# Second attention with the next octet's latents turned at the end of the present one, and routed rows scattered by token from GpSimd

## The diff under test

The first part takes the normalisation, the transposes and the copies of latents out of the octet's start. Those of octet 0 stand ahead of the loop. Those of the next octet stand at the end of the present one: normalisations on VectorE in units 30, 31, 33 and 35, two groups of transposes as fillers at units 32 and 34 ("T" 0 and 1), the other two behind the pipeline and ahead of the last projection. The loop runs over three octets; the fourth is written out behind it, without these steps.

The second part gives the table's unused slots rows of their own: the table is filled from a DRAM input `spare` with numbers from 4096 on, and the scattered numbers are now the token number for the first pick and 2048 more for the second. What is read back is `dest_of`, the row of `y_rows` to which a slot's result goes; `tok_of` is worked out from it. In the routed loop GpSimd scatters each result tile to `y_rows` by `dest_of`, behind the gather of the tile eight on, in place of SyncE's stores. `y_rows` then holds the rows of first picks in order of tokens, behind them the second picks', behind them the padding's. In the tail SyncE issues 32 plain loads of 256 KB, two per tile of X, into the place of the routed experts' weights (`wr`), with no buffer used twice, and then the stores.

```diff
-        uses = [("T", k) for k in range(OT_TILES)] + [("K", k) for k in range(2 * HC)] + [("V", b) for b in range(OB - 4)]
+        uses = [("K", k) for k in range(2 * HC)] + [("V", b) for b in range(OB - 4)]
...
+        fill |= {UNITS: ("T", 0), UNITS + 2: ("T", 1)}
+        uses += [fill[u] for u in sorted(fill)] + [("T", 2), ("T", 3), ("Y", KV - 1, OT_TILES - 1)]
...
+            def turn_next(o, k):
+                pe.wait_ge(xn_ready, o * OT_TILES + (OT_TILES + k + 1))
+                turn(k, big(o, ("T", k)))
...
+                if not isinstance(o, int):
+                    turn_next(o, 2)
+                    turn_next(o, 3)
                 project(o, KV - 1, OT_TILES - 1)
+
+            for k in range(OT_TILES):
+                pe.wait_ge(xn_ready, k + 1)
+                pe.wait_ge(big_free[k % 2], k // 2 + 1)
+                turn(k, big_ps[k % 2])
+            with pe.Fori(0, OCTETS - 1) as o:
+                octet(o)
+            octet(OCTETS - 1)
...
+                    if not isinstance(o, int) and u in (UNITS - 2, UNITS - 1, UNITS + 1, UNITS + 3):
+                        normal_next(o, (UNITS - 2, UNITS - 1, UNITS + 1, UNITS + 3).index(u))
                     if u >= 4:
...
-            sp.wait_ge(ones_ready, 1)
-            sp.dma_start(table.rearrange("(i p) o -> i (p o)", p=P), tab_sb[:]).then_inc(zeroed, 16)
+            sp.dma_start(table.rearrange("(i p) o -> i (p o)", p=P), spare).then_inc(filled, 16)
...
-                    V.tensor_copy(tok_of[:], tab_ps).then_inc(tok_ready, 1)
+                    own.mark(V.tensor_copy(dest_of[:], tab_ps))
+                    own.done(V.tensor_scalar(above, tab_ps, float(T * P), float(T * P), ALU.is_ge, ALU.mult))
+                    own.done(V.tensor_tensor(above, tab_ps, above, ALU.subtract))
+                    V.tensor_scalar(tok_of[:], above, float(T * P - 1), None, ALU.min).then_inc(tok_ready, 1)
...
-            with sp.Fori(0, MAX_TILES // 4) as r:
-                for s in range(4):
-                    sp.wait_ge(y_ready, r * 4 + s + 1)
-                    sp.dma_start(y_rows[bass.ds((r * 4 + s) * P, P), :], y_sb[:, s, :]).then_inc(y_out[s], 16)
+            for s in range(4):
+                sp.wait_ge(y_out[s], 16 * (MAX_TILES // 4))
+            sp.wait_ge(down_done, MAX_TILES)
+            for n in range(TILES):
+                for k in range(2):
+                    sp.dma_start(back[:, k, n, :], y_rows[(k * TILES + n) * P:(k * TILES + n + 1) * P, :]).then_inc(backed[n], 16)
...
+            def scatter(m):
+                pool.wait_ge(y_ready, m + 1)
+                nc.gpsimd.indirect_dma_start(y_rows, bass.IndirectOffsetOnAxis(ap=dest_of[:, m:m + 1], axis=0),
+                                             y_sb[:, m % 4, :], None).then_inc(y_out[m % 4], 16)
+
+            for i in range(DEEP, MAX_TILES + DEEP):
+                if i < MAX_TILES:
+                    pool.wait_ge(turned, i - DEEP + 1)
...
+                if i >= 2 * DEEP:
+                    scatter(i - 2 * DEEP)
+            for m in range(MAX_TILES - DEEP, MAX_TILES):
+                scatter(m)
```

More of the change, by code:

```diff
@@ L916, in take_queries, with octet @@
                                      scale=HD1 ** -0.5).then_inc(free, 1)
[L918 to L921, removed]
+            def octet(o):
                 for k in range(2 * HC):
@@ L952, in big, with turn @@
             def big(o, use):
-                n = at[use]
+                n = place(o, use)
                 pe.wait_ge(big_free[n % 2], o * (USES // 2) + (n // 2 + 1))
                 return big_ps[n % 2]
+            def turn(k, ps):
+                for c in range(CH):
+                    last = nc.tensor.transpose(ps[:, c * P:(c + 1) * P], xn[:, k % 2, c * P:(c + 1) * P], ident[:, :])
+                last.then_inc(big_done, 1)
+            def turn_next(o, k):
+                pe.wait_ge(xn_ready, o * OT_TILES + (OT_TILES + k + 1))
+                turn(k, big(o, ("T", k)))
             def values(o, b):
@@ L1053, in add, with normal_next, octet @@
                 nc.vector.scalar_tensor_tensor(row, ps[:, :], tg[:, 2:3], row, ALU.mult, ALU.add).then_inc(free, 1)
[L1055 to L1063, removed]
+            def normal_next(o, k):
+                if k >= 2:
+                    dve.wait_ge(big_done, o * USES + place(o, ("T", k - 2)) + 1)
+                t = o * OT_TILES + (OT_TILES + k)
+                nc.vector.tensor_scalar(xn[:, k % 2, :], X[:, bass.ds(t, 1), :].rearrange("p o d -> p (o d)"),
+                                        mv[:, bass.ds(t, 1), 0:1].rearrange("p o d -> p (o d)"),
+                                        rstd[:, bass.ds(t, 1)], ALU.subtract, ALU.mult).then_inc(xn_ready, 1)
+            def octet(o):
                 for b in range(OB - 4):
@@ L1100, in _ @@
                                                 X[:, bass.ds(t, 1), :].rearrange("p o d -> p (o d)")))
-                own.leave(OCTETS)
+            for k in range(OT_TILES):
+                if k >= 2:
+                    dve.wait_ge(big_done, k - 1)
+                normalise(nc, xn[:, k % 2, :], X, k, mv, rstd).then_inc(xn_ready, 1)
+            with dve.Fori(0, OCTETS - 1) as o:
+                own.enter(o, UNITS + OT_TILES)
+                octet(o)
+                own.leave(OCTETS - 1)
+            octet(OCTETS - 1)
             own.wait()
@@ L1462, in _, with routed @@
             own.wait()
-def routed(nc, X, out, ident, wr, te, slot_of, tok_of, gs, xn_rows, y_rows, b_sb, b_here, xg, gathered, w_sb):
+def routed(nc, X, out, ident, wr, te, slot_of, tok_of, dest_of, gs, xn_rows, y_rows, b_sb, b_here, xg, gathered, w_sb):
     stack = ExitStack()
```

102 lines of the change are left out of this document (55 added, 47 removed).

## The computation

```python
hidden = concatenate([context, latents], axis=1)          # latents: layernorm(x)
q = latents @ Wq.T; k = hidden @ Wk.T; v = hidden @ Wv.T  # 16 query heads, 4 key heads, 96 wide
out = softmax(q k^T / sqrt(96)) v;  x = x + tanh(g) * (out @ Wo.T)
...
gate = the two best of 16 scores per token                 # within the two best of four groups
y = sum over experts of gate * ((silu(xt @ w1 + b1) * (xt @ w2 + b2)) @ w3 + b3)
z = silu(xt @ sw1 + sb1) * (xt @ sw2 + sb2) @ sw3 + sb3    # shared expert
x = x + tanh(g) * (y + z)
```

## Where the time went without the edit

| | |
|---|---|
| median of 3 runs | 1468.84 us |
| lowest and highest | 1461.23 and 1471.04 us |
| the profiled execution | 1461.87 us |
| its span, first to last instruction | 1460.1 us |
| mean granted TensorE clock | 0.957 of full speed |
| second attention | 434 to 1134 us |
| routing and shared expert | 1135 to 1250 us |
| routed experts | 1250 to 1406 us |
| tail | 1406 to 1460 us |

### Its profile

One profiled execution on the slowest core, in us unless ns is written; L12 is line 12 of the kernel. 1 busy time (PEld: TensorE's weight loads), 2 busy tenths in 40 slices (PEclk: granted clock), 3 DMA queues, 4 the chain that ended last, 5 costly groups with the idle time before them and its releaser, 6 DMA issues. The chain is left out here.

```text
span 1460.1 us, 18857 instructions
## 1 busy us (share of the span) xinstructions
PE 1271.2 (87%) x5837; PEld 642.7 (44%) x5838; DVE 803.4 (55%) x1767; ACT 428.4 (29%) x1176; POOL 302.9 (21%) x194
## 2 busy tenths in 40 slices
PE   5588999899689999799997999989999889899940
PEld 1122222222355555445553455535555434677730
DVE  6888788997590357504573146722567662222225
ACT  6202412110122334223342234422432400244420
POOL 2655476662000000000000000000000044232336
PEclk9799999999899999999999999999999999999985
DMA  6000000000530100001000010000000831455648
GB/s 215 1 1 1 30 1 1 1 1 1 220 100 1 29 1 1 1 0 29 0 0 0 0 29 0 0 0 0 0 0 0 319 144 29 155 168 167 168 145 264
DMA packets 44975, 81.12 MB, mean 56 GB/s; under 512 B 21392, under 2 KB 22128, under 8 KB 44400
## 3 DMA queue, kind: packets, MB, share of 16 engines
q1 hardware_dynamic: 37200, 59.36, 11.4%
q0 software_dynamic: 7424, 21.00, 5.3%
q10 hardware_dynamic: 288, 0.00, 0.0%
HBM read 59.33 MB, written 21.01 MB: 55 GB/s over the span
## 5 line engine op out<-in xcount | busy, mean ns | idle before, releaser
L1217 POOL DMA_INDIRECT table<-ids,slot_of x32 | 31.1, 971 | 852.7 <-DVE slot_of L1443 843.3
L978 PE MATMUL big_ps<-wo_sb,ot 128*128 128x512 f32 x384 | 176.2, 594 | 7.6 <-DVE ot L1092 7.6
L969 PE MATMUL big_ps<-ht,wq_sb 128*128 128x512 f32 x384 | 171.4, 592 | 0.0
L935 ACT ACTIVATE probs<-s_ps,npeak 128x128 f32<-128x128 f32 x256 | 91.8, 363 | 269.7 <-PE p_ps L1025 233.0
L581 DVE TENSOR_TENSOR prod<-ring_ps,v_c 128x1024 f32<-128x1024 f32 x128 | 151.5, 1215 | 24.4 <-PE ring_ps L441 24.1
L245 POOL TENSOR_TENSOR prod<-q_p,k_c 128x2048 f32<-128x2048 f32 (+1 forms) x32 | 117.8, 3716 | 61.7 <-ACT q_p L303 61.7
L400 PE MATMUL out_ps<-prod,w 64*64 64x512 f32 x1024 | 127.4, 616 | 0.0
L441 PE MATMUL ring_ps<-attn,sel 32*128 32x512 f32 x512 | 99.1, 652 | 32.1 <-DVE prod L581 20.1
L969 PEld LDWEIGHTS big_ps<-ht,wq_sb 128*128 128x128 f32 x384 | 70.1, 190 | 73.9 <-issue 72.8
L1048 DVE COPY v<-big_ps 128x384 f32<-128x384 f32 x32 | 17.8, 558 | 152.3 <-PE big_ps L961 152.3
L978 PEld LDWEIGHTS big_ps<-wo_sb,ot 128*128 128x128 f32 x384 | 68.0, 190 | 72.9 <-issue 65.2
(11 more groups left out here) (211 smaller groups left out, 1783.8 us busy)
## 6 DMA issues: line engine op xcount, KB each, us to landing
wr<-in_w_routed SPq DMA_DIRECT2D x4, 3072.0 KB, 21.3
y_rows<-y_sb SPq DMA_DIRECT2D x48, 256.0 KB, 2.0
X<-in_x SPq DMA_DIRECT2D x4, 1024.0 KB, 9.6
ht<-in_ctx_t SPq DMA_DIRECT2D x16, 256.0 KB, 4.9
out<-X SPq DMA_DIRECT2D x16, 256.0 KB, 4.2
wq_sb<-in_wq SPq DMA_DIRECT2D x1, 3072.0 KB, 14.7
wo_sb<-in_wo SPq DMA_DIRECT2D x1, 3072.0 KB, 21.7
xn_rows<-xg SPq DMA_DIRECT2D x12, 256.0 KB, 3.0
```

Of the source, the lines that this page charges most:

```text
L935: nc.scalar.activation(probs[:, u % 3, g2, :], s_ps[u % 2][:, g2 * P:(g2 + 1) * P], ACT.Exp, bias=npeak[:, u % 3, g2:g2 + 1], accum_out=to ...
L969: last = nc.tensor.matmul(ps[:, :], wq_sb[:, c, (a * HC + k) * P:(a * HC + k + 1) * P], ht[:, c, :, 1, :], start=(c == 0), stop=(c == CH - 1))
L978: last = nc.tensor.matmul(ps[:, :], ot[:, a % 2, c, k * P:(k + 1) * P], wo_sb[:, a * HC + c, :], start=(c == 0), stop=(c == HC - 1))
```

## Timing with the edit

Change in run time: -2.6%.

The changed kernel takes **1429.56 us** (median of 4 runs, 1423.45 to 1430.8), the kernel before 1467.16 on the same chips; the ratio is 0.974, with an interval of 0.969 to 0.978. A second series gave 1429.27 and 0.974 (0.972 to 0.977). The forecast was 1427. The profiled execution took 1423.45 us, with a span of 1421.7 against 1460.1: 38.4 us less, where the sum of the prediction had 37.5.

The account below looks back on a forecast made before the run. It took TensorE's waits for VectorE at three octet turns, and a tail held by DMA traffic and GpSimd, as bounds. 23.4 + 1 + 13.1 = 37.5 from 1461.87 gave 1424.4; forecast median 1427, range 1413 to 1443.

Parts of the forecast that it names:

- The turn: Second attention's three octet turns: normalisations and transposes moved ahead save 7.8 us a turn, 23.4 for three.
- The two of units 30 and 31 ... cost nothing: Octet's end: these two normalisations precede copies used two units later, so they add 0 us to TensorE's path.
- The clock: Second attention's key matmuls: low clock after the turn's pause goes, saving 1 us, from 0 to 2.3.
- rival (b): Octet turn: TensorE also pays 2.55 us for its loop jump; turns save 16 us, 1439 as median; chance 0.14.
- The scatters: Routed loop: GpSimd's scatters take about 1 us plus 0.3 between instructions, fitting the 3.14 us step; cost 0.
- Rival (c): Routed loop: scatters from 1.6 us make GpSimd the bound; at 3 us the time is 1490 us; chance 0.04.
- The tail: After the routed loop: SyncE's plain loads and stores move 12.58 MB at 370 GB/s, 13.1 us less.
- What changes is the queue: Tail: same bytes, but q1 moved 357 GB/s and q0 271 over the whole span, so plain loads are faster.
- held by DMA traffic as much as by GpSimd, whose 32 gathers at 1.26 us are 40 us: Old tail, 53.8 us: both named as limits, with windows averaging 277 GB/s at DMA share 0.89.
- Rival (a): Tail keeps its rate as DMA engines are busy: saves 6.8 or 1.7 us, total 1431 to 1436; chance 0.17.
- The sum: Whole kernel: 23.4 + 1 + 13.1 = 37.5 us from 1461.87, giving 1424.4; median taken as 1427.

## Afterwards

### Why the prediction was right, and the step that was not

**The turn: right in mechanism; the equal totals are luck.** The octets are 7.27, 7.49 and 8.65 us shorter, 23.4 in all, and the forecast was 7.8 each and 23.4. But an octet's length also holds its key matmuls, whose clock the prediction counted by itself. At the turn alone, the gap from the last projection's start to the key matmuls lost 8.83, 8.79 and 8.75 us (forecast 8.9), and that projection came later by 1.40 each time (forecast 1.1): 22.2 for three. The rest of the 23.4 is in the main clock.

The step that failed is "The two of units 30 and 31 ... cost nothing". Two projections of octet 0 before, and one in the changed kernel, tell it together with the rows above:

```profile
589.53 2.74 PE L978 MATMUL big_ps<-wo_sb,ot 128*128 128x512 f32 x6
594.22 2.74 PE L978 MATMUL big_ps<-wo_sb,ot 128*128 128x512 f32 x6
```

```profile
589.63 2.74 PE L1011 MATMUL big_ps<-wo_sb,ot 128*128 128x512 f32 x6
```

From this projection on, the next three start 4.69, 9.30 and 13.95 us later before, and 5.08, 10.25 and 15.35 now, so the delay grows by 0.39, 0.56 and 0.45. The last two are the normalisations of units 33 and 35, 1.01 together against 1.1. The first is the one of unit 31: the projection of unit 33, which did not wait before, waits 0.22 us for ot at 594.71. The two kernels with the normalisations elsewhere bear it out: with all four moved away an octet is 1.3 to 1.4 us shorter, and TensorE's remaining waits at an octet's end are for VectorE, which sets that end.

**The clock: 1 us forecast, 1.8 measured.** The key matmuls of octets 1, 2 and 3 took 20.87, 22.06 and 21.17 us before and 20.76 each in the changed kernel (the 1.6 us between the page's two groups is over all four octets). The longest of them, before and now, and the window behind the first key matmuls there before:

```profile
789.70 22.06 PE L996 MATMUL big_ps<-ht,wk_sb 128*128 128x512 f32 x48
```

```profile
774.88 20.76 PE L1023 MATMUL big_ps<-ht,wk_sb 128*128 128x512 f32 x48
```

```profile
790.00:795.00 5.00, 5.00 (x10) 2.15 (x10) 0.00 (x0) 0.87 (x2) 0.00 (x0) 0.79 0.00 0
```

The granted clock, 0.79 in the mean there, came back to 1.00 only during these matmuls (1.00 from 795 to 800 us), which is why the octet from 2 to 3 gained 8.65 us. Turn and clock together were forecast at 24.4; the last statistics of the attention come 24.0 us earlier, 22.2 of it from the turns and 1.8 from the clock.

**TensorE's jump, rival (b): refuted.** Nothing stands between the last projection and what TensorE does next: 2.68 us behind the projection's start come the key matmuls in the changed kernel, and the transposes where the normalisations alone are moved. VectorE's own 2.55 us now lie under 20.8 us of key matmuls, where the prediction wrote 10.

**The scatters: right.** Forecast 0.95 to 1 us, 0.988 measured; step 3.14. The gather that a scatter stands behind is that of eight tiles on, where the prediction wrote four; the slack sufficed all the same. Rival (c) needed 1.6 us, and the extra gather shows that the loop behaves as that rival said once GpSimd is over the step.

**The tail: size nearly right, reason wrong.** Forecast 13.1 us less, measured 14.7. The first load starts 3.5 us behind the last copy and not 4.2, since the last scatter lands after 2.7 us and not 3.6; from there the tail takes 35.6 us and not 36.5. The windows from 1396 to 1416 run at 387 to 406 GB/s, not 370, but the first one has 242, and the stores land after 5.9 us and more, not 2.0, which gave part of that back. The failed step is "What changes is the queue": its figures, 357 GB/s for q1 and 271 for q0, compared queues that carried different kinds of transfers. With the same plain loads, q0 is as fast as q1. The prediction also had the tail "held by DMA traffic as much as by GpSimd, whose 32 gathers at 1.26 us are 40 us". The second half of that clause was the cause, at 1.35 us and 42 us, and the first was not: half the bytes took as long.

**Rival (a)** was wrong in its result, since the DMA share of 0.84 to 0.94 was no sign of a limit: it fell to 0.58 to 0.67 with half the bytes, and the gathers took as long. But its rule holds for plain transfers. The Trainium skill, "DMA: Bandwidth & Descriptors", section "Issuing engines are not separate DMA queues", says that another issuing engine saves only issue time, and the runs agree: SyncE or GpSimd for the loads (39.1 and 40.6 us), SyncE or ScalarE for the stores (39.1 and 40.0) are much the same. The section also calls the time to issue usually small beside the transfer; for the gathers it was not, 42.0 of a tail of 54.1 us, and there the measurement decides. So the rule did not speak against this change, because issue time was the limit.

**The sum.** 24.0 from the attention, 0.3 us given back in routing and routed loop, 14.7 from the tail: 38.4 of 1461.87, where the prediction had 37.5. That they lie so close is in part luck: the turn gave 1.2 less than forecast, the clock 0.8 more, the tail 1.6 more. The medians differ by 37.6. The forecast of 1427 was 2.6 low because I placed the median 2.6 us above the sum's 1424.4, less than halfway to the 7 us by which it had lain above before; it lay 6.1 us above the profiled execution.

### What to carry to other kernels

Where an octet or a loop turn waits, follow who is waited for through to its own loop jump: moving four short operations ahead of VectorE's jump gave three quarters of the turn's gain, and the free places for them are units where that engine waits, not the ones nearest to the use. A gather by row numbers has a price of its own, 1.35 us for 128 rows here, that its bytes don't change; if an engine has idle time earlier, pay for the order there and read plain later. A high DMA share doesn't prove that bytes are the limit: halve them and see whether the time moves.

### What the runs showed of the hardware

- A gather of 128 rows takes GpSimd 0.947 us in the median whether the rows are 1 or 2 KB, a scatter of 2 KB rows 0.988; 0.30 us lies between two, and in a long run of gathers some take 1.0 to 1.5 us. Contiguous loads of 256 KB by the same engine start 0.53 us apart.
- The software queue with plain loads moved 406 to 417 GB/s together with the stores, the same as or a little more than SyncE's queue with loads and stores (387 to 406).
- TensorE's granted clock stays at 1.00 through the turns, where with the pause of 5 us it fell to a mean of 0.81. Octets 1 and 2 take equal times within 0.02 us from then on; before they differed by 1.2 us.
- The unchanged first 440 us vary by 10 us between executions. In the window from 36 to 72 us the granted clock was 0.76 in the execution that reached octet 0 at 439.8, and 0.69 in the one that reached it at 449.5. That one follows from the other was not tested.
